# Value projection of a depth-6 local-attention stream: two 64-token matmuls side by side, or one over 128 tokens with a staging buffer and row-moving DMAs

## The chip, the cores and the metric

The kernel runs on one core of one Trainium2 chip. The metric is the time of one execution in device microseconds (us). Every time below is of that core.

## What is computed

The kernel takes `x` (4 x 512 tokens of 128 features, float32) through eight stages: three pairs of cross-attention and feed-forward (the feed-forward parts are an 8-expert mixture, a receptance-style token mixer and a 64-expert mixture), a fourth cross-attention, and a block of six layers of local attention and gated feed-forward. The change touches the six layers alone. Cut to what matters there:

```python
def attn_layer(x, Wqkv, qs, ksc, Wo):
    qkv = x @ Wqkv
    q, k, v = jnp.split(qkv, 3, -1)
    ...
    out = local_attention(q, k, v)
    out = out.transpose(0, 2, 1, 3).reshape(b, n, INNER)
    return out @ Wo
for i in range(DEPTH):
    x = attn_layer(shift_tokens(x), Wqkv[i], q_scale[i], k_scale[i], Wo[i]) + x
    x = ffn_layer(shift_tokens(x), ln_g[i], ln_b[i], W1[i], b1[i], W2[i], b2[i]) + x
```

There are 16 heads of 64 features, so `v` has 1,024 columns. Each window of 32 queries sees its own 32 keys and the 32 before.

## The kernel before, in words

The six layers are one stream of 96 tiles: 16 tiles of 128 tokens for each layer, four tiles for each of the four sequences. The order of work is a table written by hand, `slots`. One walk through the table is a turn. In a turn every engine takes its own steps of the table in the table's order; a step has a lag, so that turn T projects tile T, forms the scores of tile T-2 and multiplies probabilities with values for tile T-3. The turns 12 to 91 are a loop of 16 turns that runs five times. Engines are tied by counting semaphores, and each engine waits in its own order.

The steps that the prediction speaks of, with the lines of the profile of before:

- `qk` (L1010, TensorE): four matmuls of a turn, 128 tokens stationary and 512 weight columns moving, into two PSUM banks in turn. The third waits until VectorE has read the first one's bank (`uw`, L1228 and L1232). `sq` (L1149, ScalarE) squares each result; `ad` and `mul` (L1289, L1293, GpSimd) finish the rotation.
- `tr`, `pt`, `ot` (L1017, L1060, L1084, TensorE): transposes. With `v` they take turns on two PSUM banks, the ring; ScalarE empties each use (L1177), and a step waits until the use before the last of its bank is empty.
- `v` (L1026, TensorE): the value projection, in two steps of a turn (k = 0 and 1). Each makes 64 tokens: one matmul for the even heads into the partitions 0 to 63 of the bank, one for the odd heads into the partitions 64 to 127. ScalarE copies the bank to the plane `vo[:, 2t + k]`.
- `sim` (L1036, L1050, TensorE): the scores; then `max`, `sub` (L1237, L1242, VectorE), `exp` (L1164, ScalarE), `sum` (L1247, VectorE); `pv` (L1073, TensorE) multiplies with the values; `wo` (L1094, TensorE) projects out and `add` (L1261, VectorE) adds to `x`.
- `fin`, `fback`, `fg`, `fdown`: the gated feed-forward of four tiles together, in one turn of four and the next. `fg` has a gate matmul (L1112) and a value matmul (L1116), which waits for `add`.
- SyncE, `v` with k = 1: when ScalarE has emptied the bank and `pv` of tile T-3 is done, it issues four DMAs within SBUF (L1315, L1317), which copy `vo` shifted by half a window into `ve`. `pv` of the tile waits for them three turns later. On a layer's last tile the same step then issues the two loads of the next layer's value weights (L1321). The next turn's first `v` step waits for both of these (`wv`).

The lines that say this last wait and its place:

```python
elif kind == "v":
    if first and k == 0:
        pe.wait_ge(d["wv"], 32 * lay + 32)
```

A turn runs the TensorE steps in this order: `qk` 0, `tr` 3, `v` 0, `wo`, (`fback`), `pt` 0, `qk` 1, `pt` 1, (`fg` 0), `pv` 0, `tr` 0, `qk` 2, `pv` 1, `v` 1, (`fin`), `tr` 1, (`fg` 1), `ot` 0, `sim` 0, `qk` 3, `ot` 1, `sim` 1, (`fg` 2), `tr` 2.

Of the kernel before, what the change touches and what calls it, by code (L numbers as in the profile page):

```python
# [25 lines left out]
TT = 128  # L26
# [19 lines left out]
HALF = 512  # L46
# [3 lines left out]
def program(nc, A, out, x_dram, cw_dram):  # L50
    ctx = ExitStack()
    with ctx:
# [4 lines left out]
        s = {n: ctx.enter_context(nc.semaphore(n)) for n in SEMS}  # L57
# [100 lines left out]
        deep = lambda name: arena[:, DEEP_PLACE[name][0]:DEEP_PLACE[name][0] + DEEP_PLACE[name][1]]  # L158
# [5 lines left out]
        kT = deep("kT").rearrange("p (c n) -> p c n", c=8)  # L164
        qT = deep("qT").rearrange("p (a c n) -> p a c n", a=2, c=8)
        vo = deep("vo").rearrange("p (m n) -> p m n", m=8)
        ve = deep("ve").rearrange("p (m n) -> p m n", m=9)
        pflat = [deep("p")[:, r * 1024:(r + 1) * 1024] for r in range(2)]
        pe_ = [a.rearrange("p (c a j) -> p a c j", c=8, a=2) for a in pflat]
# [19 lines left out]
        def carry_wait(eng):  # L189


            eng.sem_inc(s["carried"], 1)

        d = {n: ctx.enter_context(nc.semaphore("ld_" + n)) for n in
             ("x", "cst", "L0", "L1", "L2", "L3", "gate", "rw", "wc0", "wc1", "wc2", "wc3", "wv", "lo", "ffn", "qks", "cws",
              "out", "ve0", "ve1", "ve2", "ve3", "save")}
        dring = [[ctx.enter_context(nc.semaphore(f"ld_{c['n']}_{r}")) for r in range(c["ring"])] for c in MOE]


# [800 lines left out]
        def stream_pe(pe, L, J, kind, k):  # L1000
# [19 lines left out]
            elif kind == "v":  # L1020
# [1 line left out]
                    pe.wait_ge(d["wv"], 32 * lay + 32)  # L1022
                pe.wait_ge(s["ring_ev"], SLACK + ring_no(L, ("v", J, k)) - 1)
                bank = ring_bank(("v", J, k))
                for par in range(2):
                    mm = pe.matmul(bank[64 * par:64 * par + 64, :], xs[:, at + 64 * k:at + 64 * k + 64],  # L1026
                                   wqkv[:, (4 + par) * HALF:(5 + par) * HALF], start=True, stop=True)
                mm.then_inc(s["ring_mm"], 1)
            elif kind == "sim":
                if k == 0:  # L1030
                    pe.wait_ge(s["ring_ev"], SLACK + ring_no(L, ("tr", J, 3)) + 1)
# [96 lines left out]
        def stream_act(act, L, J, kind, k):  # L1128
            T, t, lay = L * TL + J, J % NT, reads_layer(L, J)
            I = L * NB + J // NT  # L1130
            n, p, b = 4 * T + k, J % 2, J % TL // NT
            if kind == "shift":

                at, start = t * TT, J % TL * TT
                if J < TL:
                    act.wait_ge(s["blk"], SLACK + NB * Y + b + 1)
                if J >= 4:
                    act.wait_ge(s["ring_mm"], SLACK + ring_no(L, ("v", J - 4, 1)) + 1)
                    act.wait_ge(s["qk_mm"], SLACK + 4 * (T - 4) + 4)
                act.wait_ge(s["fblk"], SLACK + I - 3)  # L1140
                carry_wait(act)
                act.activation(xs[0:64, at:at + TT], x[0:64, start:start + TT], ACT.Copy)
                first = 0 if t else 1
                act.activation(xs[64:128, at + first:at + TT],
                                 x[64:128, start + first - 1:start + TT - 1], ACT.Copy).then_inc(s["xs"], 1)
            elif kind == "sq":
                act.wait_ge(s["qk_mm"], SLACK + n + 1)
                act.wait_ge(s["n2"], SLACK + n - 1)
                act.activation(sq[k % 2], ps[k % 2][:, :], ACT.Square).then_inc(s["sq"], 1)  # L1149
            elif kind == "rs":  # L1150
                act.wait_ge(s["n2c"], SLACK + T + 1)
                act.activation(lnn[:, p, :], n2[:, p, :], ACT.Ln).then_inc(s["lnn"], 1)
                act.wait_ge(s["lnn"], SLACK + T + 1)
                act.activation(rs0[:, p, :], lnn[:, p, :], ACT.Exp, scale=-0.5).then_inc(s["rs0"], 1)
            elif kind == "fxf":
                act.wait_ge(s["lblk"], SLACK + 4 * I + 4)
                act.wait_ge(s["ln_in"], SLACK + DEEP + I)
                act.wait_ge(s["xf0"], SLACK + 1)
                carry_wait(act)
                act.activation(xf[0:64, :], x[0:64, b * BT:(b + 1) * BT], ACT.Copy)  # L1160
                act.activation(xf[64:128, 1:BT], x[64:128, b * BT:(b + 1) * BT - 1], ACT.Copy).then_inc(s["xs_ffn"], 1)
            elif kind == "exp":
                act.wait_ge(s["lcen"], SLACK + T + 1)
                act.activation(pflat[p], pflat[p], ACT.Exp).then_inc(s["lex"], 1)  # L1164
            elif kind in ("tr", "v", "pt", "ot"):
                four = slice(4 * (k % 2), 4 * (k % 2) + 4)
                bank = ring_bank((kind, J, k))
                act.wait_ge(s["ring_mm"], SLACK + ring_no(L, (kind, J, k)) + 1)
                if kind == "v":
                    dst, src = vo[:, 2 * t + k, :], bank[:, :]  # L1170
                elif kind == "tr":
                    dst = qT[:, t % 2, four, :] if k < 2 else kT[:, four, t * TT:(t + 1) * TT]
                    src = by_four(bank[:, :])
                else:
                    dst = (ptl if kind == "pt" else oT)[:, four, :]
                    src = by_four(bank[:, :])
                act.activation(dst, src, ACT.Copy).then_inc(s["ring_ev"], 1)  # L1177
            elif kind == "fback":
                if J % TL == 0:
                    act.wait_ge(d["ffn"], 48 * lay + 48)  # L1180
                act.wait_ge(s["ln_back"], SLACK + DEEP + I + 1)
                act.wait_ge(s["f_mm"], SLACK + 6 * I)
                carry_wait(act)
                act.activation(xnT, ps[6][:, :], ACT.Identity, bias=lvec[:, 1:2], scale=lvec[:, 0:1])\
                   .then_inc(s["xn"], 1)
            elif kind == "fg":
                w = DCH[k]
                if k == 0:
                    act.preload_act_table_set("gelu_and_others")
                act.wait_ge(s["f_mm"], SLACK + 6 * I + 2 * k + 1)  # L1190
                act.wait_ge(s["fh"], SLACK + 3 * I + (k - 1 if k else 0))
                act.activation(fgel[0:w, k % 2, :], ps[6][0:w, :], ACT.Gelu,
                               bias=lvec[0:w, 6 + k:7 + k]).then_inc(s["gelu"], 1)
                if k == 2:
                    act.preload_act_table_set("natural_log_exp_and_others")
# [102 lines left out]
        def stream_sp(sp, L, J, kind, k):  # L1298
# [8 lines left out]
            elif kind == "v" and k == 1:  # L1307

                sp.wait_ge(s["ring_ev"], SLACK + ring_no(L, ("v", J, 1)) + 1)
                carry_wait(sp)  # L1310
                sp.wait_ge(s["lo_mm"], SLACK + T - 2)
                carry_wait(sp)
                for par in range(2):
                    lo = 64 * par
                    sp.dma_start(ve[lo:lo + 32, 2 * t:2 * t + 2, :], vo[lo:lo + 32, 2 * t:2 * t + 2, :])\  # L1315
                      .then_inc(d[f"ve{t}"], 16)
                    sp.dma_start(ve[lo + 32:lo + 64, 2 * t + 1:2 * t + 3, :],  # L1317
                                 vo[lo + 32:lo + 64, 2 * t:2 * t + 2, :]).then_inc(d[f"ve{t}"], 16)
                if last:
                    for h in (4, 5):  # L1320
                        sp.dma_start(wqkv[:, h * HALF:(h + 1) * HALF],  # L1321
                                     A["Wqkv"][:, bass.ds((lay + 1) * QKV + h * HALF, HALF)]).then_inc(d["wv"], 16)
            elif kind == "wo" and last:
                sp.wait_ge(s["ly"], SLACK + T + 1)
                carry_wait(sp)
                sp.dma_start(wlo, A["Wlo"][:, bass.ds((lay + 1) * LH * LD, LH * LD)]).then_inc(d["lo"], 16)
            elif kind == "fres" and J % TL == TL - NT and J < DEPTH * TL - NT:
                sp.wait_ge(s["fblk"], SLACK + I + 1)
                carry_wait(sp)
                sp.dma_start(w1, A["W1"][:, bass.ds((lay + 1) * 2 * DI, 2 * DI)]).then_inc(d["ffn"], 16)  # L1330
                sp.dma_start(w2, A["W2"][:, bass.ds((lay + 1) * 3 * D, 3 * D)]).then_inc(d["ffn"], 16)
                sp.dma_start(lvec[:, :], A["lvec"][:, bass.ds((lay + 1) * 9, 9)]).then_inc(d["ffn"], 16)
# [120 lines left out]
        def _(pe):  # L1453
# [16 lines left out]
             L3w=(30848, 2048), xna=(32896, 2048), wmoe=(34944, 2176), work=(37120, 3584), xpad=(40704, 516),  # L1470
             xblk=(41220, 512), xtok=(41732, 512), cwT=(42244, 512), rk=(42756, 1024))
DEEP_PLACE = dict(kT=(0, 4096), vo=(4096, 4096), ve=(8192, 4608), qT=(12800, 2048), tabs=(14848, 6144),
                  qks=(20992, 768), p=(21760, 2048), sq1=(23808, 512), wqkv=(24704, 3072), wlo=(27776, 1024),
                  w1=(28800, 682), w2=(29482, 384), u=(30848, 4096), w=(34944, 2048), pt=(37120, 1024),
                  otok=(38144, 1024), oT=(39168, 1024), sq0=(40192, 512), xf=(41220, 512), hid=(42244, 1536),
                  xs=(43780, 512), gelu=(44292, 1024))
ARENA = 45316
# [100 lines left out]
```

## Time and profile before

| | |
|---|---|
| median of three runs | 3455.46 us (3442.15, 3455.46, 3458.17) |
| the profiled execution | 3444.89 us, its span 3443.1 us |
| TensorE matmul busy | 3086.1 us, 90% of the span |
| VectorE, ScalarE, GpSimd busy | 59%, 46%, 44% |
| granted TensorE clock, mean | 0.944 |
| the stream of six layers | from about 1578 us to the end |
| DMA queue of SyncE | 149.01 MB, 17.1% of 16 engines |

The span lies between the first and the last instruction; the 1.8 us between it and the execution's time lie around it. "Busy" counts matmuls with ends that are modelled, so the starts of the instructions say more than their durations where they are pipelined. A granted clock of 1.0 is 2.4 GHz and 0.5 is 1.2 GHz, the engine's two levels; a value between is a mean over both. In a timeline row, the bracket at the end gives the engine's idle time before the row and what ended it.

### The profile page before, as it was taken

What the parts mean: (1) busy time and instruction counts of PE and PEld (TensorE: products, weight loads), DVE (VectorE), ACT (ScalarE), POOL (GpSimd) and SP (SyncE); (2) the same over time, 40 slices, a digit from 0 to 9 for tenths busy, and PEclk for the clock granted to TensorE, in tenths of its full rate; (3) what the DMA queues carried; (4) which work ended last, traced back from release to release, by engine and by line L of the source; (5) the groups of instructions that cost most, each with busy time, mean ns of one, the idle gap of its engine ahead of it and who ended that gap; (6) DMA issues with size and microseconds to landing.
All of it is one profiled execution on the core that took longest, in us unless ns stands there. A gap on an engine that the chain in (4) does not pass through costs nothing. (4 is left out here: it accounts for less than half of the span.)

```text
span 3443.1 us, 94265 instructions
## 1 busy us (share of the span) xinstructions
PE 3086.1 (90%) x35940; PEld 1722.9 (50%) x35940; DVE 2036.1 (59%) x3914; ACT 1579.5 (46%) x2852; POOL 1501.9 (44%) x1277
## 2 busy tenths in 40 slices
PE   6849989689499999896999999999999999999996
PEld 4524435255244444353555555555555555555554
DVE  5742225355322222256877787777777777777783
ACT  2512225256122222254656565665566566556563
POOL 4714432122144444335544554544454455454551
PEclk8869999699699999998999999999999999999998
DMA  2011100000344444201112112111211111111110
GB/s 70 1 38 38 56 19 1 0 0 1 85 128 110 123 117 118 56 1 38 33 28 51 46 27 52 34 40 28 51 40 33 37 48 39 29 45 46 33 27 32
DMA packets 57720, 154.70 MB, mean 45 GB/s; under 512 B 13281, under 2 KB 28290, under 8 KB 49634
## 3 DMA queue, kind: packets, MB, share of 16 engines
q1 hardware_dynamic: 57314, 149.01, 17.1%
q8 instruction: 289, 4.73, 0.6%
q14 instruction: 117, 0.96, 0.1%
HBM read 95.94 MB, written 2.69 MB: 29 GB/s over the span
## 5 line engine op out<-in xcount | busy, mean ns | idle before, releaser
L1289 POOL TENSOR_TENSOR arena<-arena 128x512 f32<-128x512 f32 x384 | 488.2, 1271 | 782.7 <-DVE arena L1232 782.7
L1177 ACT ACTIVATE arena<-ps 128x512 f32<-128x512 f32 x960 | 561.1, 595 | 310.6 <-PE ps L1017 145.3
L791 POOL TENSOR_TENSOR arena<-arena 128x512 f32<-128x512 f32 (+1 forms) x288 | 364.5, 1265 | 436.7 <-DVE arena L765 405.4
L765 DVE TENSOR_TENSOR arena<-ps,arena 128x512 f32<-128x512 f32 (+1 forms) x288 | 199.0, 691 | 581.7 <-PE ps L629 579.5
L1010 PE MATMUL ps<-arena 128*128 128x512 f32 x768 | 414.1, 621 | 58.7 <-DVE arena L1232 31.7
L670 ACT ACTIVATE arena<-ps 128x512 f32<-128x512 f32 (+1 forms) x288 | 171.8, 597 | 600.8 <-PE ps L627 600.8
L1293 POOL TENSOR_TENSOR arena<-arena,rs 128x512 f32<-128x512 f32 x384 | 400.9, 1044 | 69.5 <-DVE rs L1216 69.5
L1203 DVE TENSOR_REDUCE n<-arena 128x8 f32<-128x512 f32 x384 | 256.8, 669 | 193.3 <-ACT arena L1149 193.2
L1149 ACT ACTIVATE arena<-ps 128x512 f32<-128x512 f32 x384 | 228.8, 596 | 236.0 <-PE ps L1010 235.4
L627 PE MATMUL ps<-arena 128*128 128x512 f32 (+1 forms) x576 | 296.5, 596 | 20.0 <-DMA arena<-cw_M 20.0
L635 PE MATMUL ps<-arena 128*128 128x512 f32 (+1 forms) x576 | 293.0, 596 | 8.6 <-POOL arena L791 8.6
L629 PE MATMUL ps<-arena 128*128 128x512 f32 (+1 forms) x576 | 295.8, 595 | 0.0
L1017 PE MATMUL ps<-cst,arena 128*128 128x128 f32 x1536 | 246.7, 284 | 16.9 <-POOL arena L1293 16.7
L1232 DVE TENSOR_TENSOR arena<-ps,arena 128x512 f32<-128x512 f32 x384 | 261.3, 680 | 0.0
L1228 DVE TENSOR_TENSOR arena<-ps,arena 128x512 f32<-128x512 f32 x384 | 261.2, 680 | 0.0
L1017 PEld LDWEIGHTS ps<-cst,arena 128*128 128x128 f32 x1536 | 171.7, 142 | 164.1 <-issue 107.5
L1094 PEld LDWEIGHTS ps<-arena 128*128 128x128 f32 x1536 | 180.9, 193 | 78.5 <-issue 78.4
L1026 PE MATMUL ps<-arena 128*64 128x512 f32 x768 | 210.5, 627 | 5.2 <-ACT arena L1177 3.4
L574 POOL TENSOR_TENSOR arena<-arena,rc 128x616 f32<-128x616 f32 x96 | 116.9, 1217 | 206.1 <-DVE rc L539 206.0
L1094 PE MATMUL ps<-arena 128*128 128x128 f32 x1536 | 199.1, 283 | 1.5 <-ACT arena L1177 0.8
L232 POOL TENSOR_TENSOR rstd<-var,neghalf 128x4 f32<-128x4 f32 x56 | 58.3, 1040 | 322.7 <-DVE var L268 322.7
L1254 DVE TENSOR_TENSOR arena<-ps,lrc 128x1024 f32<-128x1024 f32 x96 | 117.6, 1225 | 128.9 <-PE ps L1073 128.1
(190 smaller groups left out, 4798.3 us busy)
## 6 DMA issues: line engine op xcount, KB each, us to landing
arena<-arena SPq DMA_DIRECT2D x384, 128.0 KB, 2.5
arena<-cw_M SPq DMA_DIRECT2D x32, 768.0 KB, 5.5
arena<-cw_M SPq DMA_DIRECT2D x32, 512.0 KB, 6.1
arena<-in_Wqkv SPq DMA_DIRECT2D x36, 256.0 KB, 2.9
arena<-cw_M SPq DMA_DIRECT2D x8, 1024.0 KB, 7.8
arena<-cw_M SPq DMA_DIRECT2D x32, 256.0 KB, 5.6
arena<-in_M2gu SPq DMA_DIRECT2D x48, 128.0 KB, 2.1
arena<-in_Wlo SPq DMA_DIRECT2D x6, 512.0 KB, 3.9
```

Source lines behind the costliest of these rows:

```text
L627: pe.matmul(ps[4 + st % 2][0:ch[k], :], wgu[m][r][:, o:o + ch[k]], xna[:, j * BT:(j + 1) * BT], start=True, stop=True).then_inc(s["gu_mm"], 1)
L629: pe.matmul(ps[6 + st % 2][0:ch[k], :], wgu[m][r][:, H + o:H + o + ch[k]], xna[:, j * BT:(j + 1) * BT], start=True, stop=True).then_inc(s[ ...
L635: pe.matmul(ps[j][:, :], wdn[m][r][0:ch[k], k * D:(k + 1) * D], hid[0:ch[k], v % 3, :], start=False, stop=False, skip_group_check=True).th ...
L791: pool.tensor_tensor(hid[0:ch[k], st % 3, :], gup[0:ch[k], st % 2, :], cwb[r][0:ch[k], j * BT:(j + 1) * BT], ALU.mult).then_inc(s["hid"], 1)
L1010: pe.matmul(ps[k % 2][:, :], xs[:, at:at + TT], wqkv[:, k * HALF:(k + 1) * HALF], start=True, stop=True).then_inc(s["qk_mm"], 1)
L1017: mm = pe.transpose(bank[:, c * TT:(c + 1) * TT], uu[:, 4 * (J % 2) + k, c * 128:(c + 1) * 128], ident)
L1094: mm = pe.matmul(ps[7][:, 0:TT], wlo[:, c * 128:(c + 1) * 128], oT[:, c, :], start=(c == 0), stop=(c == 7))
L1177: act.activation(dst, src, ACT.Copy).then_inc(s["ring_ev"], 1)
L1228: dve.tensor_tensor(heads(u), heads(ps[k % 2][:, :]), cos.to_broadcast([128, 8, LD]), ALU.mult)
L1232: dve.tensor_tensor(halves(w), halves(ps[k % 2][:, :])[:, :, ::-1, :], sin.rearrange("p l (a e) -> p l a e", a=2).to_broadcast([128, 8, 2, ...
L1289: pool.tensor_tensor(u, u, ww[:, k, :], ALU.add).then_inc(s["ad"], 1)
L1293: pool.tensor_tensor(heads(u), heads(u), rs[:, p, 8 * k:8 * k + 8].unsqueeze(2) .to_broadcast([128, 8, LD]), ALU.mult).then_inc(s["rope"], 1)
```

## The change

Each `v` step now projects all 128 tokens of the tile for one half of the heads: step 0 the even heads, step 1 the odd ones, each as one matmul with 128 stationary columns. The bank then holds the tokens 0 to 127 in the partitions 0 to 127. ScalarE copies it to a plane of a staging buffer, `vtok[:, k]`. Four DMAs within SBUF, 128 KB each, bring the rows to their places in `vo`; SyncE waits until all four have landed and then issues the four copies to `ve` as before. ScalarE's first copy of the next tile waits until the staging buffer has been read. Some buffers move within the arena to make room for 1,024 columns.

```diff
+        vtok = deep("vtok").rearrange("p (a n) -> p a n", a=2)
...
-                for par in range(2):
-                    mm = pe.matmul(bank[64 * par:64 * par + 64, :], xs[:, at + 64 * k:at + 64 * k + 64],
-                                   wqkv[:, (4 + par) * HALF:(5 + par) * HALF], start=True, stop=True)
-                mm.then_inc(s["ring_mm"], 1)
+                pe.matmul(bank[:, :], xs[:, at:at + TT], wqkv[:, (4 + k) * HALF:(5 + k) * HALF],
+                          start=True, stop=True).then_inc(s["ring_mm"], 1)
...
-                    dst, src = vo[:, 2 * t + k, :], bank[:, :]
+                    if k == 0 and J:
+                        act.wait_ge(d["vo"], 64 * T)
+                        carry_wait(act)
+                    dst, src = vtok[:, k, :], bank[:, :]
...
                 sp.wait_ge(s["lo_mm"], SLACK + T - 2)
                 carry_wait(sp)
                 for par in range(2):
+                    for m in range(2):
+                        sp.dma_start(vo[64 * par:64 * par + 64, 2 * t + m, :], vtok[64 * m:64 * m + 64, par, :])\
+                          .then_inc(d["vo"], 16)
+                sp.wait_ge(d["vo"], 64 * T + 64)
+                carry_wait(sp)
+                for par in range(2):
                     lo = 64 * par
                     sp.dma_start(ve[lo:lo + 32, 2 * t:2 * t + 2, :], vo[lo:lo + 32, 2 * t:2 * t + 2, :])\
                       .then_inc(d[f"ve{t}"], 16)
```

On TensorE, around the two `v` steps of one turn (L1026; L1094 is `wo`, L1010 `qk`, L1073 `pv`, L1017 and L1084 transposes), the order before is:

```order
L1026 MATMUL ps<-arena 64x512 x2
L1094 MATMUL ps<-arena 128x128 x8
L1060 MATMUL ps<-cst,arena 128x128 x4
L1010 MATMUL ps<-arena 128x512
L1060 MATMUL ps<-cst,arena 128x128 x4
L1073 MATMUL ps<-arena 32x64 x32
L1017 MATMUL ps<-cst,arena 128x128 x4
L1010 MATMUL ps<-arena 128x512
L1073 MATMUL ps<-arena 32x64 x32
L1026 MATMUL ps<-arena 64x512 x2
L1017 MATMUL ps<-cst,arena 128x128 x4
L1084 MATMUL ps<-cst,arena 128x128 x4
```

The same rows of the change, whose lines stand one lower or higher (`qk` is L1011, `wo` L1093):

```order
L1026 MATMUL ps<-arena 128x512
L1093 MATMUL ps<-arena 128x128 x8
L1059 MATMUL ps<-cst,arena 128x128 x4
L1011 MATMUL ps<-arena 128x512
L1059 MATMUL ps<-cst,arena 128x128 x4
L1072 MATMUL ps<-arena 32x64 x32
L1018 MATMUL ps<-cst,arena 128x128 x4
L1011 MATMUL ps<-arena 128x512
L1072 MATMUL ps<-arena 32x64 x32
L1026 MATMUL ps<-arena 128x512
L1018 MATMUL ps<-cst,arena 128x128 x4
L1083 MATMUL ps<-cst,arena 128x128 x4
```

Nothing changes place; each pair of matmuls into 64 partitions has become one into 128.

On SyncE, at the last tile of a layer (`in_Wqkv` is the weight in HBM, all else lies in SBUF), the order before is:

```order
L1311 REGISTER_ALU [waits ring_ev]
L1315 DMA arena<-arena 32x1024 [waits lo_mm]
L1317 DMA arena<-arena 32x1024
L1315 DMA arena<-arena 32x1024
L1317 DMA arena<-arena 32x1024
L1321 ISA
L1321 DMA arena<-in_Wqkv 128x512
L1321 ISA
L1321 DMA arena<-in_Wqkv 128x512
L1303 REGISTER_ALU
L1305 ISA [waits qk_mm]
L1305 DMA arena<-in_Wqkv 128x512
```

And in the change (the copies to `ve` are L1323 and L1325 there, the value weights L1329):

```order
L1313 REGISTER_ALU [waits ring_ev]
L1317 DMA arena<-arena 64x512 [waits lo_mm]
L1317 DMA arena<-arena 64x512 x3
L1319 ISA
L1323 DMA arena<-arena 32x1024 [waits ld_vo]
L1325 DMA arena<-arena 32x1024
L1323 DMA arena<-arena 32x1024
L1325 DMA arena<-arena 32x1024
L1329 ISA
L1329 DMA arena<-in_Wqkv 128x512
L1329 ISA
L1329 DMA arena<-in_Wqkv 128x512
```

Four DMAs and a wait for their landing now stand ahead of the copies to `ve`, and so ahead of both loads of the value weights and of the load of the last `k` weights behind them (L1305 before, L1307 now).

## Rows read from the trace of the kernel before

**Rows 1.** Busy time by stretch: us, then busy us of PE, PEld, DVE, ACT, POOL, clock, DMA.

```profile
2000.00:2500.00 500.00, 472.21 (x8558) 288.02 (x8556) 382.50 (x680) 297.35 (x550) 242.90 (x215) 0.99 0.16 39
```

**Rows 2.** Timeline of PE, turns 50 and 51: start, duration, operation, idle before.

```profile
2502.73 1.10 PE L1010 MATMUL ps<-arena 128*128 128x512 f32 x2 [0.76 <-DVE arena L1232]
...
2504.55 1.08 PE L1026 MATMUL ps<-arena 128*64 128x512 f32 x4
2505.55 0.66 PE L1017 MATMUL ps<-cst,arena 128*128 128x128 f32 x4
...
2512.39 0.60 PE L1017 MATMUL ps<-cst,arena 128*128 128x128 f32 x4
2512.92 1.08 PE L1026 MATMUL ps<-arena 128*64 128x512 f32 x4
2513.93 2.05 PE L1094 MATMUL ps<-arena 128*128 128x128 f32 x16
...
2520.18 1.10 PE L1010 MATMUL ps<-arena 128*128 128x512 f32 x2 [0.77 <-DVE arena L1232]
...
2525.68 1.12 PE L1010 MATMUL ps<-arena 128*128 128x512 f32 x2
2526.64 0.60 PE L1084 MATMUL ps<-cst,arena 128*128 128x128 f32 x4
```

**Rows 3.** Timeline of DVE, turn 51: `max` after the scores of turn 50.

```profile
2511.16 1.23 DVE L1237 TENSOR_REDUCE lmx<-ps 128x16 f32<-128x1024 f32 x1 [0.46 <-PE ps L1050]
```

**Rows 4.** Timeline of PE, turns 52 and 53, which hold the feed-forward.

```profile
2534.10 0.60 PE L1060 MATMUL ps<-cst,arena 128*128 128x128 f32 x4
2534.53 1.02 PE L1010 MATMUL ps<-arena 128*128 128x512 f32 x2
2535.39 0.60 PE L1060 MATMUL ps<-cst,arena 128*128 128x128 f32 x4
...
2537.34 1.10 PE L1116 MATMUL ps<-arena 128*128 128x512 f32 x2 [0.48 <-DVE x L1261]
...
2552.50 1.08 PE L1026 MATMUL ps<-arena 128*64 128x512 f32 x4 [0.17 <-ACT arena L1177]
```

**Rows 5.** Timeline of ACT: after the second `v` of turn 50, the fourth `qk` of 51.

```profile
2505.67 1.18 ACT L1177 ACTIVATE arena<-ps 128x512 f32<-128x512 f32 x2 [1.21 <-PE ps L1026]
...
2526.84 0.60 ACT L1149 ACTIVATE arena<-ps 128x512 f32<-128x512 f32 x1 [0.97 <-PE ps L1010]
```

**Rows 6.** Timeline of SP's DMA queue, end of the layer at turn 47.

```profile
2448.55 0.52 SPq L1315 DMA_DIRECT2D arena<-arena  x1
...
2450.38 0.60 SPq L1317 DMA_DIRECT2D arena<-arena  x1
2451.18 1.34 SPq L1321 DMA_DIRECT2D arena<-in_Wqkv  x2
```

**Rows 7.** Landing of the fourth copy within SBUF (L1317, issued at 2450.38).

```profile
DMA to landing us min/median/max: 3.6/3.6/3.6
```

**Rows 8.** Line L1321, the second load of value weights, issued at 2452.2.

```profile
L1321 SPq DMA_DIRECT2D arena<-in_Wqkv x1: 338/338/338, 2452.2 to 2452.2; - x1
...
DMA to landing us min/median/max: 2.9/2.9/2.9
```

**Rows 9.** Timeline of PE, first `v` step of turn 48, a new layer.

```profile
2455.36 1.08 PE L1026 MATMUL ps<-arena 128*64 128x512 f32 x4
```

**Rows 10.** Line L1321, all five ends of layers: who waited, us in total, times.

```profile
  PE ps L1026: 1.4, 2
```

**Rows 11.** Timeline of PE after two of the loop's four returns, at 2682 and 2074.

```profile
2682.73 2.04 PE L1010 MATMUL ps<-arena 128*128 128x512 f32 x2 [4.84 <-issue]
...
2123.93 1.10 PE L1010 MATMUL ps<-arena 128*128 128x512 f32 x2 [0.77 <-DVE arena L1232]
```

**Rows 12.** Busy time by stretch: 8 us behind two of the four returns.

```profile
2378.50:2386.50 8.00, 8.00 (x41) 5.19 (x42) 4.43 (x10) 3.40 (x8) 3.30 (x4) 0.81 0.01 3
2682.73:2690.73 8.00, 8.00 (x34) 4.92 (x35) 4.15 (x9) 2.71 (x6) 3.03 (x3) 0.63 0.02 4
```

More of the change, by code:

```diff
@@ L195, in program @@
              ("x", "cst", "L0", "L1", "L2", "L3", "gate", "rw", "wc0", "wc1", "wc2", "wc3", "wv", "lo", "ffn", "qks", "cws",
-              "out", "ve0", "ve1", "ve2", "ve3", "save")}
+              "out", "vo", "ve0", "ve1", "ve2", "ve3", "save")}
         dring = [[ctx.enter_context(nc.semaphore(f"ld_{c['n']}_{r}")) for r in range(c["ring"])] for c in MOE]
@@ L1472 @@
 DEEP_PLACE = dict(kT=(0, 4096), vo=(4096, 4096), ve=(8192, 4608), qT=(12800, 2048), tabs=(14848, 6144),
-                  qks=(20992, 768), p=(21760, 2048), sq1=(23808, 512), wqkv=(24704, 3072), wlo=(27776, 1024),
-                  w1=(28800, 682), w2=(29482, 384), u=(30848, 4096), w=(34944, 2048), pt=(37120, 1024),
+                  qks=(20992, 768), p=(21760, 2048), sq1=(23808, 512), wqkv=(24320, 3072), wlo=(27392, 1024),
+                  w1=(28416, 682), w2=(29098, 384), vtok=(29482, 1024), u=(30848, 4096), w=(34944, 2048), pt=(37120, 1024),
                   otok=(38144, 1024), oT=(39168, 1024), sq0=(40192, 512), xf=(41220, 512), hid=(42244, 1536),
```

## Prediction

> **What bounds the kernel now.** I read the busy time by stretch first, since the change touches the stream of six layers alone. In a stretch of it TensorE's matmuls are busy 472 of 500 us and VectorE 383 [rows 1]. So TensorE looks like the bound, and the reader could stop there. The timeline of one turn says more. The third `qk` of a turn waits 0.76 and 0.77 us for VectorE's `uw` [rows 2], and VectorE's `max` waited for the scores, `sim` on L1050, before it [rows 3]. The turn is thus a ring: from the third `qk` TensorE runs through `pv`, the second `v` and `sim`; then VectorE runs `max`, `sub`, `sum`, `uw`; then the third `qk` starts again. One ring is 2520.18 - 2502.73 = 17.45 us here [rows 2]. The first `v` step lies in VectorE's half, where TensorE waits at the end anyway; the second lies in TensorE's half.
>
> Of each four turns two look so. In the other two, which hold the feed-forward, TensorE has no such wait, but others: 0.48 us for `add` before the value matmul of `fg`, and 0.17 us for ScalarE before the first `v` step of the next turn [rows 4].
>
> **Part 1: one matmul for two.** The two matmuls of a step already run side by side. A float32 matmul shows as two instructions; the four of a `v` step take 1.08 us together [rows 2], the two of one full `qk` matmul, over the same 512 columns, 1.02 [rows 4]. So no array time is halved. What differs is what is lost at the edges. From the transposes ahead to the first `v` it takes 2512.92 - 2512.39 = 0.53, and from the transposes ahead to a full `qk` 2534.53 - 2534.10 = 0.43; from `v` to its follower 1.01, from `qk` to its follower 0.86 [rows 2, 4]. A first `v` step in a full row of work so saves 0.10 + 0.15 = 0.25. The second `v` step has `pv` ahead of it, in tiles of 64 by 32, as the fourth `qk` has `sim`; that `qk` takes 0.96 to its follower against 1.00 [rows 2], so 0.05 is saved.
>
> The Trainium skill ("TensorEngine Tiling (Array Packing)", Key Properties) says that a change of the tiling mode drains the engine. By that rule alone the second step, too, would lose one drain of about 0.15 as estimated from the first step's rows, and the sum below would be some 5 us lower (48 turns by 0.10, those in which no emptying counts). The rows of the fourth `qk`, which stands between the same kinds of neighbour, allow only the 0.05.
>
> What of this lies on the path, turn by turn of four: in the turn with `fback` the 0.25 of the first step ends in the wait for `add`, which grows, and the second step saves 0.05. In the next turn the first step starts when ScalarE lets it; a `qk` that starts after a wait lasts 1.10 [rows 2], no less than the step now, so I take nothing. In the last two turns the 0.25 falls into VectorE's half, and the wait of 0.77 becomes 1.0. For the second step in two of the four turns it is ScalarE's emptying that counts, since `ot` waits for its bank: it begins 2505.67 - 2504.55 = 1.12 behind the `v`, and 2526.84 - 2525.68 = 1.16 behind a full `qk` that follows tiles of 64 by 32 [rows 2, 5], so there 0.04 is lost. Per four turns: -0.05 + 0.04 + 0.04 - 0.05, which is **nothing**. The bounds: 0.04 lost in each of 96 turns, +4 us, or all of the saving on the path, (0.25 + 0.05) x 96 = -29 us.
>
> **Part 2: 384 more DMAs and the wait for them.** The trace has none of 64 rows by 2 KB within SBUF; the nearest are the copies to `ve`, of the same 128 KB. Three starts take 2450.38 - 2448.55 = 1.83, and the fourth lands 3.6 behind its start [rows 6, 7]: 5.4 us from the first start to the last landing. Inside a layer this costs nothing: `pv` needs `ve` three turns, over 50 us, later, ScalarE's next copy into the staging buffer follows a `v` step that starts 6.8 us after the first DMA at the earliest [rows 6, 9], and SyncE has no other work behind it. If that cover went, a wait would show at `pv` or in front of ScalarE's copy.
>
> At a layer's end something does stand behind it on SyncE: the two loads of the next layer's value weights. Before, they start at 2451.18, the second lands at 2452.2 + 2.9 = 2455.1 and the first `v` of the new layer starts at 2455.36 [rows 6, 8, 9]: the slack is under 0.3. At two of the five ends TensorE already waits, 1.4 us together [rows 10]. Now the loads come later by the four DMAs and their landing, 5.4 + 0.1 = 5.5 us. The nearest row gives that price, and I take it; the ends are 4.2 (three starts, and a landing of 2.4 as the quicker copies have) and 6.7 (a start that stalls by 1.3, and 3.6). TensorE so waits 5.5 - 0.2 = 5.3 more at three ends and 5.5 at two, 27 us. Behind TensorE's queue stand `wo` and the whole turn; ScalarE and VectorE run dry. At the three ends that did not wait, the 0.48 wait for `add` is used up: -1.5.
>
> **Part 3: the clock.** The loop's four returns show what a pause of this length does. After 4.84 us of idle TensorE a `qk` took 2.04 in place of 1.02 [rows 11], and the granted clock was a mean of 0.63 over the next 8 us; behind the mildest of the four returns it was 0.81 [rows 12]. In 8 us of work that is 3.0 and 1.5 us lost; the middle, 2.2, times five is **+11 us**. Below there is nothing (a pause without a fall), above 15.
>
> **The sum**: 0 + 27 - 1.5 + 11 = **+36 us**. The profiled execution took 3444.9 (its span and 1.8 around it), so it would take 3481. It lies 10.6 below the median of the three runs; the mean of all four is 3450.2, and I put the sum on that: **3486 us**.
>
> **The rivals.**
> 1. TensorE is the path in every turn, as the busy share alone says: then part 1 gives -29 in place of nothing, and the sum is +7, 3457 us, not measurably slower. It decides once a `v` step saves on the path about what an end of a layer costs in 32 steps. For it speaks 94% busy; against it the 0.77 waits for VectorE, into which the first step's gain falls. Chance 0.10.
> 2. The pause does not lower the clock, or its fall ends with the pause: 36 - 11 = +25, 3475. Against it are four falls at four returns. Chance 0.17.
> 3. The stall at a layer's end is made good in later turns, by their waits for VectorE of 0.77: then nothing is left, 3450, no change. Against it: two turns behind a return of the loop the third `qk` still waits 0.77 [rows 11], as it would not if the delay were being made good; VectorE's half of the ring starts from the delayed `sim`. Chance 0.07.
> 4. Both 1 and 3: -29, 3421, faster. Chance 0.04.
>
> **How the numbers follow.** The forecast has 0.62. The range holds it with its bounds and the rivals 1 and 2: the low end is rival 1, 3457; the high end has 6.7 us and 3.0 us at each of five ends, 48 us, on the median of 3455: 3503. What is left out are rivals 3 and 4 and the tails. About 0.5%, 17 us, is what a measurement of this kernel can tell from no change. Slower by more: 0.61 of the forecast, 0.14 of rival 2, 0.01 of rival 1, 0.76. Within: 0.07 + 0.06 + 0.03 + 0.01, 0.17. Faster: 0.04 and 0.03 of rival 1, 0.07.
>
> **What would show it.** Right: five waits of TensorE on `in_Wqkv` at the first `v` step of a layer, 5 to 6 us each, 27 to 30 in all; a granted clock under 0.85 in the 8 us behind each; the third `qk` waiting about 1.0 for VectorE in two of four turns, with turn lengths unchanged within 0.1; the copies to `ve` starting about 5.5 later, with no wait of `pv` on them. Wrong: no such waits, turns shorter by 0.2 or more in the middle of a layer, or a wait of ScalarE on the staging buffer.

## The result and the profile after

| | before | after |
|---|---|---|
| median | 3445.98 us (7 runs, 3442.15 to 3458.17) | 3476.18 us (7 runs, 3468.88 to 3491.85) |
| ratio | | 1.0081, 95% interval 1.0055 to 1.0106 |
| the profiled execution | 3444.89 us | 3485.06 us |

The kernel became slower by 0.8%, about 28 us (the ratio on 3446; 19 to 37 by its interval). The forecast was +36, and 3486 us.

The two profiled executions lie 40.2 us apart, more than the medians, so I first cut the span in two. The stages ahead of the stream are not touched by the change. The start of the first `qk` of turn 0 is at 1577.8 us in the trace before and at 1591.0 in the one after: 13 us ahead of the first changed instruction. Some 10 of them arise at one place (busy time by stretch, before and then after; columns: stretch, us, busy time and instructions of TensorE, its weight loads, VectorE, ScalarE and GpSimd, granted clock, DMA share, GB/s):

```profile
70.00:95.00 25.00, 22.95 (x144) 14.19 (x141) 21.07 (x52) 13.15 (x24) 18.58 (x13) 0.92 0.00 1
```
```profile
70.00:95.00 25.00, 25.00 (x103) 15.03 (x96) 15.56 (x41) 8.37 (x16) 13.32 (x11) 1.00 0.00 1
```

In the same 25 us TensorE issued 144 matmuls in the one and 103 in the other. Further executions of both kernels, below, start the stream at 1580.1 and at 1585.0 us, and three other kernels with the changed step start it at 1576.2 to 1578.8, so this part varies between executions and is not the change's. It is left out of what follows, and everything is counted inside the stream: from the first `qk` of turn 0 to that of turn 95 it takes 1766.9 us before and 1791.9 after, **+25.0**.

The waits of the `v` line show the main piece at once (L1026 of the kernel after, its idle time by what ended it: us and times; `issue` counts only the loading of the stationary operand, which stands still beside the same waits):

```profile
  issue: 30.6, 14
  DMA arena<-in_Wqkv: 26.7, 5
  ACT arena L1179: 12.4, 43
```

Before, the same group had 1.4 us in 2 waits [rows 10]. The timeline of TensorE at the third of the five layer ends answers to [rows 9]:

```profile
2475.86 1.02 PE L1011 MATMUL ps<-arena 128*128 128x512 f32 x2
...
2477.70 0.65 PE L1018 MATMUL ps<-cst,arena 128*128 128x128 f32 x4 [0.82 <-POOL arena L1295]
2483.98 2.07 PE L1026 MATMUL ps<-arena 128*128 128x512 f32 x2 [5.63 <-DMA arena<-in_Wqkv]
2485.84 2.54 PE L1093 MATMUL ps<-arena 128*128 128x128 f32 x11
```

and SyncE's queue there, to [rows 6]:

```profile
2471.45 2.84 SPq L1317 DMA_DIRECT2D arena<-arena  x4
2477.81 0.54 SPq L1323 DMA_DIRECT2D arena<-arena  x1
2478.40 0.59 SPq L1325 DMA_DIRECT2D arena<-arena  x1
2479.03 0.59 SPq L1323 DMA_DIRECT2D arena<-arena  x1
2479.66 0.59 SPq L1325 DMA_DIRECT2D arena<-arena  x1
2480.45 0.95 SPq L1329 DMA_DIRECT2D arena<-in_Wqkv  x2
```

Read it downward. The four new DMAs start at 2471.45; SyncE then waits for their landing, and the first copy to `ve` starts 6.36 us later. Only behind the four copies come the value weights, at 2480.45, and TensorE stands until they land. When it starts again, its matmul takes 2.07 where a full `qk` takes 1.02, and 1.86 passes to the follower: the lower of its two clock levels. The granted clock in the 8 us behind each of the five pauses (same columns as above):

```profile
1862.50:1870.50 8.00, 8.00 (x35) 5.96 (x36) 1.84 (x4) 2.88 (x5) 2.26 (x2) 0.72 0.05 17
2173.77:2181.77 8.00, 8.00 (x35) 5.79 (x36) 1.87 (x5) 3.17 (x6) 2.27 (x2) 0.76 0.05 18
2483.98:2491.98 8.00, 8.00 (x35) 5.96 (x36) 1.27 (x3) 2.98 (x6) 2.27 (x2) 0.73 0.06 22
2792.56:2800.56 8.00, 8.00 (x36) 5.31 (x36) 2.26 (x6) 3.65 (x6) 2.27 (x2) 0.82 0.05 18
3101.68:3109.68 8.00, 8.00 (x35) 5.96 (x36) 1.38 (x3) 2.93 (x6) 2.26 (x2) 0.73 0.05 16
```

Eight us times what each lacks to 1.00 is 2.2, 1.9, 2.2, 1.4 and 2.2: 9.9 us.

The load of the last `k` weights, which stands behind the new wait too, held nobody up: the idle time of the `qk` line (54.5 us) ended with VectorE (42.2) and `issue` (12.2).

In the middle of a layer the timeline shows the cheaper step and no gain from it (TensorE in the kernel after: turn 51 and, in the last row, turn 52; it answers to [rows 2, 4]):

```profile
2541.22 0.60 PE L1018 MATMUL ps<-cst,arena 128*128 128x128 f32 x4
2541.66 1.02 PE L1026 MATMUL ps<-arena 128*128 128x512 f32 x2
2542.52 1.95 PE L1093 MATMUL ps<-arena 128*128 128x128 f32 x16
...
2544.89 0.66 PE L1059 MATMUL ps<-cst,arena 128*128 128x128 f32 x4 [0.43 <-ACT arena L1179]
...
2548.99 1.10 PE L1011 MATMUL ps<-arena 128*128 128x512 f32 x2 [0.77 <-DVE arena L1234]
2550.80 1.12 PE L1026 MATMUL ps<-arena 128*128 128x512 f32 x2
2551.76 0.49 PE L245 MATMUL ps<-cst,arena 128*128 128x128 f32 x3
...
2566.15 1.10 PE L1115 MATMUL ps<-arena 128*128 128x512 f32 x2 [0.83 <-DVE x L1263]
```

The first `v` step comes 0.44 behind the transposes and its follower 0.86 behind it, 0.53 and 1.01 before [rows 2]. The 0.24 ends in front of `pt` 0, where TensorE now waits 0.43 for ScalarE; the third `qk` still waits 0.77. In the turn with `fback` the wait for `add` is 0.83, where it was 0.48 [rows 4].

### The profile page after: what moved, and what is told of

The parts are those of the page before. It is cut to its first block and busy times, and to the rows that moved or that the text cites. A ratio compares the mean times of both kernels' runs of the same rounds, so it can differ in the third digit from the quotient of the medians.

```text
span 3483.3 us, 94232 instructions
## 1 busy us (share of the span) xinstructions
PE 3079.2 (88%) x35556; PEld 1772.4 (51%) x35556; DVE 2036.6 (58%) x3914; ACT 1574.4 (45%) x2852; POOL 1501.2 (43%) x1277
## 5 line engine op out<-in xcount | busy, mean ns | idle before, releaser
L1011 PE MATMUL ps<-arena 128*128 128x512 f32 x768 | 412.2, 619 | 54.5 <-DVE arena L1234 42.2
L1026 PE MATMUL ps<-arena 128*128 128x512 f32 x384 | 216.9, 648 | 30.3 <-DMA arena<-in_Wqkv 26.7
L1093 PEld LDWEIGHTS ps<-arena 128*128 128x128 f32 x1536 | 194.0, 200 | 54.8 <-issue 54.5
L1093 PE MATMUL ps<-arena 128*128 128x128 f32 x1536 | 197.2, 283 | 1.5 <-ACT arena L1179 0.8
```

Of the source, the lines that this page charges most:

```text
L1011: pe.matmul(ps[k % 2][:, :], xs[:, at:at + TT], wqkv[:, k * HALF:(k + 1) * HALF], start=True, stop=True).then_inc(s["qk_mm"], 1)
L1093: mm = pe.matmul(ps[7][:, 0:TT], wlo[:, c * 128:(c + 1) * 128], oT[:, c, :], start=(c == 0), stop=(c == 7))
```

## Experiments

Eight kernels ran, the two unchanged ones twice. To read them by one measure, the table divides the stream of each profiled execution by turns. A turn's length is the distance of the starts of the first `qk` of two neighbouring turns in TensorE's timeline. "Layer ends" are the turns 16, 32, 48, 64 and 80, which begin a layer; "loop returns" the eight turns 27, 28, 43, 44, 59, 60, 75 and 76, beside the four returns; "inside" the other 78 from turn 4 on.

| us | first 4 turns | layer ends (each) | loop returns | inside | stream |
|---|---|---|---|---|---|
| before | 51.5 | 113.2 (22.65) | 178.6 | 1423.6 | 1766.9 |
| before_again | 52.3 | 113.6 (22.72) | 172.2 | 1424.4 | 1762.4 |
| after | 49.2 | 144.6 (28.91) | 174.7 | 1423.4 | 1791.9 |
| after_again | 49.5 | 142.5 (28.50) | 172.2 | 1423.0 | 1787.2 |
| after_loads_first | 49.4 | 112.4 (22.48) | 174.5 | 1420.9 | 1757.3 |
| before_loads_first | 52.5 | 111.4 (22.28) | 178.2 | 1423.8 | 1765.9 |
| before_loads_late | 52.2 | 144.2 (28.84) | 178.0 | 1423.3 | 1797.8 |
| before_loads_held | 51.4 | 127.9 (25.59) | 177.6 | 1423.0 | 1779.9 |
| after_warm | 51.1 | 131.4 (26.27) | 165.7 | 1421.3 | 1769.4 |
| double_rows | 52.0 | 114.4 (22.89) | 179.4 | 1431.9 | 1777.7 |

The theory: the loss is the place of the two weight loads in SyncE's queue, and the value projection itself costs and gives nothing. The rival: the 384 DMAs, or the new form of the step, cost something by themselves.

### The loads ahead of the row copies

In the kernel after, on SyncE (the vacated place is the one shown with "-"):

```diff
+                if last:
+                    for h in (4, 5):
+                        sp.dma_start(wqkv[:, h * HALF:(h + 1) * HALF], ...).then_inc(d["wv"], 16)
...
                 for par in range(2):
                     for m in range(2):
                         sp.dma_start(vo[64 * par:64 * par + 64, 2 * t + m, :], ...)
...
-                if last:
-                    for h in (4, 5):
-                        sp.dma_start(wqkv[:, h * HALF:(h + 1) * HALF], ...).then_inc(d["wv"], 16)
```

> The changed kernel, with one thing moved: at a layer's end SyncE issues the two loads of the next layer's value weights as soon as the last value projection has been emptied, ahead of the four new DMAs and the wait for them. Theory (the weights' loads stand behind the new wait): the five waits at the first v step, 26.7 us, go, and the fall of the clock behind them; the five turns fall from 28.9 to about 22.5 us, and the kernel is 31 us below the change and some 6 to 8 us below the kernel before, about 0.998 of it. Rival A (the 384 DMAs and the two new waits cost time in every turn): it stays above the kernel before by 10 us or more. Rival B (the new places in the arena cost time): the same, above the kernel before.

Measured: 3435.69 us, beside 3445.28 of the kernel before; the ratio is 0.9969 (0.9953 to 0.9986). Waits of L1026 and TensorE's timeline at the same end as above:

```profile
  ACT arena L1179: 12.4, 43
  issue: 2.7, 9
```
```profile
2451.62 0.65 PE L1018 MATMUL ps<-cst,arena 128*128 128x128 f32 x4 [0.77 <-POOL arena L1295]
2452.11 1.02 PE L1026 MATMUL ps<-arena 128*128 128x512 f32 x2
2452.97 1.95 PE L1093 MATMUL ps<-arena 128*128 128x128 f32 x16
```

No wait for the weights is left, and the layer ends are back at 22.48 us. All 384 DMAs are still there, so the place of the loads is the loss, and with it mended this kernel beats both, by a little more than expected. Of the 9.6 us that its stream is shorter than that of before, 2.0 are in the first four turns, 0.8 at the layer ends, 2.7 inside, and 4.1 at the loop returns, which vary on their own (below).

The same move in the kernel before asks whether that gain is the loads' alone. There the block goes to the same place, ahead of SyncE's wait for `pv`:

```diff
+                if last:
+                    for h in (4, 5):
+                        sp.dma_start(wqkv[:, h * HALF:(h + 1) * HALF], ...).then_inc(d["wv"], 16)
                 sp.wait_ge(s["lo_mm"], SLACK + T - 2)
...
-                if last:
-                    for h in (4, 5):
-                        sp.dma_start(wqkv[:, h * HALF:(h + 1) * HALF], ...).then_inc(d["wv"], 16)
```

> The kernel before, with the same move of the two loads ahead of its copies to ve. Theory: only the two waits of 1.4 us together at the first v step go; 1 to 3 us less, 0.999 to 1.000 of the kernel before. Rival (what the loads' earlier place gives is a gain in itself, whatever the value projection looks like): 6 us less or more, as much as the changed kernel with the loads first.

Measured: 3444.25 us, ratio 0.9994 (0.998 to 1.0008). The layer ends give back 1.8 us, where TensorE had waited 1.4 [rows 10], and no more is seen. With the loads early in both, the 128-token step stands 0.25% ahead of the 64-token one, with intervals that still overlap: by the two profiles 3.1 us in the first four turns, 2.9 inside, and 3.7 at the returns, where one execution says little, less 1.0 at the layer ends.

### The kernel before with its loads late

Here the value projection stays as it was; SyncE only waits at a layer's end, for the landing of the `ve` copies and then for one more load of half of the weights, so that the true loads start about as late as in the kernel after. That half is loaded twice.

```diff
                 if last:
+                    sp.wait_ge(d[f"ve{t}"], 64 * (L * (TL // 4) + J // 4) + 64)
+                    carry_wait(sp)
+                    sp.dma_start(wqkv[:, 4 * HALF:5 * HALF], ...).then_inc(d["late"], 16)
+                    sp.wait_ge(d["late"], 16 * lay + 16)
+                    carry_wait(sp)
                     for h in (4, 5):
```

> The kernel before, its value projection untouched; at a layer's end SyncE waits until the copies to ve have landed, issues one of the two weight loads once more ahead of them and waits for it, so that the two loads start 5.4 to 6 us later than before, as in the change. Theory: the first v step of five layers waits 5 to 6 us each, 27 to 30 us in all, the granted clock falls behind it as in the change, and the kernel is 30 to 38 us above the kernel before, ratio 1.009 to 1.011. Rival A (the change's time comes from its DMAs and waits in every turn): under 10 us. Rival C (a delay at a layer's end is made good in later turns): under 10 us as well, with the five waits there.

Measured: 3482.42 us, ratio 1.0109 (1.0079 to 1.0138). The waits of the `v` line:

```profile
  issue: 42.8, 76
  DMA arena<-in_Wqkv: 25.2, 5
  ACT arena L1177: 12.9, 43
```

The old projection with five waits of 25.2 us in all has layer ends of 28.84 us, against 28.91 in the kernel after. The delay alone makes the whole loss. The five waits are fewer than the 27 to 30 us expected; the time is as expected. It comes out slower than the kernel after, though the intervals overlap (1.0109 beside 1.0081): with the loads late in both, too, the 128-token step stands 0.28% ahead.

### Half of the delay

The same without the extra load: only the first two lines of that edit.

> The kernel before; at a layer's end SyncE waits until the copies to ve have landed before it issues the two weight loads, so that these start 2.8 to 3.0 us later. Theory: the first v step waits 2.6 us more at each of five ends; the turns there grow by about 2, less the wait for add of 0.5, and the granted clock does not fall, or in part: 8 to 14 us above the kernel before, ratio 1.002 to 1.004. If the clock falls as it does behind the longer pauses: 18 to 24 us, ratio 1.005 to 1.007. Rival C (a delay is made good later): no change.

Measured: 3461.57 us, ratio 1.0045 (1.0025 to 1.0064), between the two cases of the text. The five pauses were 2.14, 2.77, 2.27, 2.71 and 1.82 us; four ended with the loads, the third, by the profile, with ScalarE's emptying of the bank. The granted clock in the 8 us behind the first to fifth was 0.79, 0.63, 1.00, 0.79 and 0.79; the second and third as rows (the waits of the `v` line for the loads first, then columns as above):

```profile
  DMA arena<-in_Wqkv: 9.4, 4
```
```profile
2153.57:2161.57 8.00, 8.00 (x35) 5.86 (x36) 3.61 (x7) 2.08 (x4) 3.33 (x3) 0.63 0.00 1
2460.89:2468.89 8.00, 8.00 (x105) 5.33 (x106) 5.94 (x13) 5.33 (x8) 4.04 (x5) 1.00 0.04 14
```

Where the clock did not fall, the turn is 23.98 us, in the other four 25.32 to 27.32. Part 3 of the prediction so is a loss beside the wait, not the same time told twice. The pause without a fall, 2.27, is longer than two of the pauses with one, so the length of a pause did not decide by itself here.

### The pause filled

In the kernel after, 22 matmuls on zeros go ahead of the first `v` of a layer, behind the waits for a PSUM bank that is free then. They use data that is there and write nothing that is read.

```diff
                 if first and k == 0:
+                    if J:
+                        pe.wait_ge(s["lblk"], SLACK + T - 4)
+                        pe.wait_ge(s["fh"], SLACK + L * 3 * NB + wo_at[J - 4])
+                        for _ in range(22):
+                            pe.matmul(ps[7][:, :], identb[:, :], zerob[:, :], start=True, stop=True)
                     pe.wait_ge(d["wv"], 32 * lay + 32)
```

> The changed kernel, with 22 bfloat16 matmuls of zeros, 0.22 us each, 4.8 us in all, put ahead of the first v step of each new layer, into the bank that wo writes next; they add nothing to the result. Theory (a part of the cost is the clock's fall behind the pause): the v step still starts 5.0 to 5.6 us late, but at the full clock, 0.86 to its follower in place of 1.86; the five turns fall from 28.9 to about 27 us, and the kernel is 8 to 12 us below the change. Rival (the fall of the clock is absorbed by other waits and the pause alone costs): the same time as the change within 3 us.

Measured: 3452.94 us, ratio to before 1.0028 (1.001 to 1.0046): 23 us below the kernel after by the medians, 18 by the ratios, where 8 to 12 were expected. TensorE at the third end:

```profile
2452.74 0.65 PE L1018 MATMUL ps<-cst,arena 128*128 128x128 f32 x4 [0.77 <-POOL arena L1300]
2453.23 4.91 PE L1027 MATMUL ps<-zerob,identb 128*128 128x512 bf16 x22
2458.16 1.12 PE L1031 MATMUL ps<-arena 128*128 128x512 f32 x2
2459.11 1.95 PE L1098 MATMUL ps<-arena 128*128 128x128 f32 x16
```

The `v` step starts 7.15 us behind its turn's start (mean of five), 0.66 earlier than in the kernel after, and its follower comes 0.95 behind it, not 1.86. The layer ends fall from 28.91 to 26.27 each, 13.2 us in all: 3.3 for the earlier start, and 9.9 for the clock. Another 9 us lie at the loop returns, which the edit doesn't touch. Their 165.7 is below the other nine executions (172.2 to 179.4), and behind two of the four returns the granted clock stayed at 1.00. That is seen once in the other nine, in the second execution of the kernel before; this experiment doesn't explain it.

The run also gives the size of what a turn makes good. The first `v` step starts 4.61 us later in its turn than in the kernel before (mean of five), and the turn is 26.27 - 22.65 = 3.62 longer: 0.99 us of the delay is made good. In the kernel after the step starts 5.27 later and the turn is 6.26 longer. If as much is made good there, the clock costs 6.26 - (5.27 - 0.99) = 1.98 us per end, 9.9 in all: the same as from the granted clocks above.

### The row copies twice

Is the cover of the 384 DMAs wide or narrow? On the kernel with the loads first, each set of four is issued and awaited twice. ScalarE's count in its wait for the staging buffer becomes 128 for each turn.

```diff
-                for par in range(2):
-                    for m in range(2):
-                        sp.dma_start(vo[64 * par:64 * par + 64, 2 * t + m, :], ...)
-                sp.wait_ge(d["vo"], 64 * T + 64)
+                for again in range(2):
+                    for par in range(2):
+                        for m in range(2):
+                            sp.dma_start(vo[64 * par:64 * par + 64, 2 * t + m, :], ...)
+                    sp.wait_ge(d["vo"], 128 * T + 64 + 64 * again)
```

> The changed kernel with the weights' loads first, and the four row-moving DMAs with their wait done twice, one set after the other, in each of the 96 tiles: 384 more DMAs and 96 more waits, 5.4 us more on SyncE in every turn. Theory (inside a layer all of it is covered): the same time as after_loads_first within 5 us, 0.996 to 0.998 of the kernel before; ScalarE waits up to 1.5 us for the staging buffer in some turns, since the second set lands some 11 us after the first start, without effect on the end. Rival A (each DMA or wait costs something in every turn): 10 us or more above after_loads_first, from 0.1 us a turn.

Measured: 3458.2 us, ratio to before 1.0028 (1.0009 to 1.0046), some 20 us above the kernel with one set. The expectation missed. The idle time of ScalarE's ring copy shows why:

```profile
  DMA arena<-arena: 29.1, 35
```

With one set this line is not there, neither in the kernel after nor in the one with the loads first. In turn 50 (ScalarE, then TensorE):

```profile
2505.67 1.09 ACT L1179 ACTIVATE arena<-ps 128x512 f32<-128x512 f32 x2 [0.64 <-DMA arena<-arena]
```
```profile
2506.32 0.66 PE L1059 MATMUL ps<-cst,arena 128*128 128x128 f32 x4 [0.21 <-ACT arena L1179]
```

The copy into the staging buffer waits for the second set, and `pt` waits for the copy, since it wants the ring. Of the 20.4 us that the stream is longer than with one set, 11.0 lie inside the layers, and nearly all of these in two turns of four, the kind of 50 and 51: 4.7 and 5.3, beside 0.3 and 0.7 in the other two. A price of each DMA or wait, as rival A has it, would lie in every turn. So one set lies beside other work and a second does not: the eight issues, with the wait between the sets, take 8.26 us (SyncE's queue below), and the first `ve` copy follows 10.04 behind the first start, 3.7 more than with one set, where 5.4 more were expected.

```profile
2495.60 8.26 SPq L1322 DMA_DIRECT2D arena<-arena  x8
2505.64 0.54 SPq L1328 DMA_DIRECT2D arena<-arena  x1
```

### Both kernels once more

One more execution of each, unchanged, asks how much of the small differences belongs to one execution.

> The kernel before, unchanged, profiled a second time. Theory (what differs in the earlier stages and at the loop's four returns differs between executions of one kernel): the four pairs of turns at the returns sum to 174 to 180 us and the stream's start lies anywhere from 1573 to 1592 us; the turns inside a layer and the five at the layers' ends are the same within 0.1 us on average, 22.65 at the ends.

> The changed kernel, unchanged, profiled a second time. Theory: five waits of 5.0 to 5.6 us again and 28.4 to 29.4 us for each of the five turns at a layer's end, whatever the stream's start; the turns inside a layer as in the kernel before within 0.1 us on average. Rival (the pauses at the loop's returns are shorter because of the changed value step): the eight turns there sum to 174 to 176 us here and to 178 us or more in the kernel before.

Measured: 3443.43 and 3472.51 us. The stream of this pair differs by 24.8 us, 25.0 in the first pair. The mean of the layer ends repeats within 0.5 us (a single one within 1.1), and the first four turns within 0.8 (52.3 and 49.5). The loop returns do not: 178.6 and then 172.2 us for the same kernel before, below the 174 to 180 expected, 174.7 and 172.2 for after. That the step makes the returns shorter is thus not shown.

Nor is it shown that the step makes the first four turns shorter. The kernel with the filled pause has the same instructions there as the kernel after, and takes 51.1 us. What goes with the difference is the granted clock in turn 0: 0.83 or 0.84 in the three executions with 49.2 to 49.5 us, 0.74 in that one, 0.69 with the doubled set (52.0), and 0.70 to 0.75 in the five executions with the old step (51.4 to 52.5).

The five waits are 24.0 us in this execution of the kernel after; four are 5.0 to 5.3, as expected, and one is 3.65:

```profile
  issue: 27.9, 14
  DMA arena<-in_Wqkv: 24.0, 5
  ACT arena L1179: 12.4, 43
```

## Why it came out so

The direction, the place and the mechanism of the loss were forecast. What missed is who takes up small times: where the saved 0.25 us goes, and how much of a delay the turn makes good. Step by step, with the 25.0 us of the stream:

- **Part 1, "nothing".** Inside the layers 1423.6 us before and 1423.4 after. The edges of the first step are as forecast (0.24 saved, 0.25 forecast). Those of the second are 0.96 to its follower against 1.00, the 0.04 that the rows gave (the prediction wrote 0.05). The Trainium skill's rule ("TensorEngine Tiling (Array Packing)", Key Properties), that a mode change drains the engine, would have given the second step 0.15 by the prediction's estimate. Its row shows 0.04, and the measurement decides. What missed is where the 0.25 goes in the last two turns of four: not into the third `qk`'s wait, 1.0 forecast and 0.77 found, but one step earlier, into a wait of `pt` for ScalarE. For the kernel as a whole "nothing" stays open: two comparisons with the loads at the same place, early or late, put the new step 0.25 and 0.28% ahead, some 9 us, each with intervals that overlap, and no trace shows where these lie.
- The first four turns, where the stream fills, are 2.3 us shorter. The forecast did not have that; it goes with the granted clock of turn 0, and that the step causes it is not shown.
- **Part 2, the wait, +27.** Five waits, 26.7 us, 1.4 of which were there before: +25.3. That this came so near is in part luck. SyncE's way from its first DMA to the weights grew by 6.4, not by the 5.5 forecast: from 2451.18 - 2448.55 = 2.6 us [rows 6] to 2480.45 - 2471.45 = 9.0 at the third end, and it began 0.2 later in the turn. The wait grew less there: 0.3 was slack, the weights were used 2483.98 - 2480.45 = 3.5 behind their start, where they had landed 3.9 behind it [rows 6, 8], and the step itself was ready 0.3 later, behind transposes that waited for GpSimd.
- **What is made good, -1.5.** The right sign, but too small: about 1.0 us at each of five ends, some 5 in all. The 0.48 for `add` was the only slack that I counted.
- **Part 3, the clock, +11.** Measured 9.9, in two ways; the filled pause gives it back.
- The loop returns are 3.9 us shorter in the profiled pair. That was not forecast, and the two executions of the kernel before differ by 6.4.

Five ends at +6.27 are +31.3: 25.3 of waits, 0.9 because the step was ready later, -5.0 made good and 9.9 of clock, within 0.2. With -2.3, -3.9 and -0.1 that is the +25.0. Against the forecast's +36 the ends are 5 us lower, most of it what the turn makes good. The measured medians lie 28 us apart; where their 3 us beyond the stream's 25 lie is not shown.

The rivals. TensorE as the path in every turn falls: inside the layers nothing changed. No fall of the clock falls by the rows behind the five pauses. That later turns make the stall good falls too: against the kernel before, the four turns behind an end are together 0.25 us shorter on average, and with the delay alone not shorter at all, while the layer ends are as long.

The forecast said that no wait of ScalarE on the staging buffer would show, and with one set none did. How near that was, the doubled set shows.

## What to carry to other kernels

Before adding a wait to a DMA queue's engine, list all that is issued behind it, also what is issued once in sixteen turns: here 384 DMAs showed no cost of their own, and ten loads that they delayed cost 0.8%. When such a load does not need the wait, issue it ahead of it. And when a step becomes cheaper off the path, look for the time one wait further on rather than in the end time.

## What was not expected of the hardware

- The pause of TensorE beside a loop return is not the same in each execution of one kernel: eight turns took 178.6 and 172.2 us before, and 165.7 in the run whose five other pauses were filled. The pause was 3.1 to 5.0 us in the ten profiled executions, and the granted clock in the 8 us behind it lay between 0.61 and 1.00. What sets either stays open.
- A pause of 1.82 us was followed by a lower granted clock (0.79), one of 2.27 was not. What tells the two apart is not shown here.
- Four DMAs of 128 KB within SBUF, issued in a row and then awaited, took 6.36 us from the first start to SyncE's next start, where 5.4 was estimated from [rows 6, 7].
